# A two-layer transformer with routed experts on one core: the first expert matrix loaded in sixteen transfers, and the second layer's gate results spread over three PSUM banks

## The diff under test

Layer 0's first expert matrix comes in one transfer for each expert, issued when the two tiles that lay in its place have been projected, and TensorE waits for all of them together before the experts. In layer 1 (`nm` is 0 there) the transposed rows and logits of a tile go to one of three banks of `gps` in turn, and the counts to a bank of their own, `cps`. The waits change with it: the transposes of a tile wait for the logits of three tiles earlier, and the counts no longer wait for the next tile's logits but for the places of the group before. Layer 0 keeps its one bank and its waits.

```diff
-        gps = m.psum(c, tag + "gps", [P, 512])
+        banks = 1 if nm else 3
+        gps = m.psum(c, tag + "gps", [P, banks, 512])
+        cps = gps[:, 0, :] if nm else m.psum(c, tag + "cps", [P, 512])[:]
...
                 def turn_rows(i):
                     pe.wait_ge(t_ok, i + 1)
-                    if i >= 1:
-                        pe.wait_ge(lg_ok, i)
-                    if i > TG:
+                    if i >= banks:
+                        pe.wait_ge(lg_ok, i - banks + 1)
+                    if nm and i > TG:
                         pe.wait_ge(rb_ok, (i - 1) // TG)
                     for k in range(2):
-                        mm = pe.transpose(gps[0:DC, k * P:(k + 1) * P], tr[:, i % 8, k * DC:(k + 1) * DC], m.ident[:])
+                        mm = pe.transpose(gps[0:DC, i % banks, k * P:(k + 1) * P], tr[:, i % 8, k * DC:(k + 1) * DC], m.ident[:])
...
                 def count(g):
                     pe.wait_ge(sel_ok, g + 1)
-                    pe.wait_ge(lg_ok, min(TG * g + TG + 1, NT))
+                    if nm:
+                        pe.wait_ge(lg_ok, min(TG * g + TG + 1, NT))
+                    elif g >= 1:
+                        pe.wait_ge(rb_ok, g)
...
-                        mm = pe.matmul(gps[:, k * 64:k * 64 + TG * E], by[:], sel[:].rearrange("p t e -> p (t e)"),
+                        mm = pe.matmul(cps[:, k * 64:k * 64 + TG * E], by[:], sel[:].rearrange("p t e -> p (t e)"),
...
-                pe.wait_ge(w_in, 48)
+                pe.wait_ge(w_in, w_count)
...
-                sp.wait_ge(p_mm, E0 * 2 * 768 // (HP * P))
-                sp.dma_start(w1[0:DC], m.ins["w1_0"][0:DC]).then_inc(w_in, 16)
+                for e in range(E0):
+                    sp.wait_ge(p_mm, 2 * e + 2)
+                    sp.dma_start(w1[0:DC, e], m.ins["w1_0"][0:DC, e]).then_inc(w_in, 16)
                 sp.dma_start(w1[DC:DC + 1], m.ins["w1_0"][DC:DC + 1]).then_inc(w_in, 16)
```

More of the change, by code:

```diff
@@ L940, in gate @@
                     for k in range(2):
-                        mm = pe.matmul(gps[:, 256:256 + cols], tT[:, i % 2, k, :], gw[:, k, :], start=(k == 0), stop=(k == 1))
+                        mm = pe.matmul(gps[:, i % banks, 256:256 + cols], tT[:, i % 2, k, :], gw[:, k, :], start=(k == 0), stop=(k == 1))
                     mm.then_inc(gd_mm, 1)
@@ L996, in copy_rows @@
                         act.wait_ge(gd_mm, i - 1)
-                    act.activation(tT[:, i % 2], gps[0:DC, 0:2 * P].rearrange("p (c n) -> p c n", c=2), ACT.Copy).then_inc(tT_ok, 1)
+                    act.activation(tT[:, i % 2], gps[0:DC, i % banks, 0:2 * P].rearrange("p (c n) -> p c n", c=2), ACT.Copy).then_inc(tT_ok, 1)
                 def repeat(i):
@@ L1081, in logits @@
                     dve.wait_ge(gd_mm, i + 1)
-                    dve.tensor_tensor(G[:, i, :], gps[:, 256:256 + cols], gb[:], ALU.add).then_inc(lg_ok, 1)
+                    dve.tensor_tensor(G[:, i, :], gps[:, i % banks, 256:256 + cols], gb[:], ALU.add).then_inc(lg_ok, 1)
                 def choose(g):
@@ L1113, in places @@
                         link(dve.tensor_tensor(run[:, TG * g + k + 1, :], run[:, TG * g + k, :],
-                                               gps[:, 64 + k * E:64 + (k + 1) * E], ALU.add))
-                    dve.tensor_tensor(pos[:], run[:, t, :], gps[:, 0:TG * E].rearrange("p (t e) -> p t e", e=E),
+                                               cps[:, 64 + k * E:64 + (k + 1) * E], ALU.add))
+                    dve.tensor_tensor(pos[:], run[:, t, :], cps[:, 0:TG * E].rearrange("p (t e) -> p t e", e=E),
                                       ALU.add).then_inc(rb_ok, 1)
@@ L1250, in len_of, with experts @@
     return t[:].shape[1]
-def experts(m, tag, xs, E, C, gated, tiles, w1, w2, w_in, expert, at_row, w2_name=None, beside=None):
+def experts(m, tag, xs, E, C, gated, tiles, w1, w2, w_in, expert, at_row, w_count, w2_name=None, beside=None):
     I = C * P
@@ L2035, in model @@
                 w2 = m.sb(c, "w2_0", [P, E0, I0 // P, D])
-                experts(m, "x0", m.xs[0], E0, I0 // P, True, SLOT0, w1, w2, w_in, expert, at_row, "w2_0")
+                experts(m, "x0", m.xs[0], E0, I0 // P, True, SLOT0, w1, w2, w_in, expert, at_row, 16 * (E0 + 2), "w2_0")
             gather(m, "ga0", m.h, weight, comb, E0, K0, 0, stats)
@@ L2060, in model @@
                 green.start(G[:].rearrange("p t e -> p e t"), E1)
-            experts(m, "x1", m.xs[1], E1, I1 // P, False, SLOT1, w1, w2, w_in, expert, at_row,
+            experts(m, "x1", m.xs[1], E1, I1 // P, False, SLOT1, w1, w2, w_in, expert, at_row, 48,
                     beside=lambda dve, i, part: green.step(dve, 2 * i + part, part))
```

## The program it belongs to

```python
h = concatenate([tok(x), txt])
h = h + L0_attn(layernorm(h))          # pooled linear attention
h = h + L0_ffn(layernorm(h))
#   t = rmsnorm(x) * norm_scale
#   g = t @ gate_w.T + gate_b ; top_k(g, 4) ; softmax over the four
#   out = sum over chosen experts of weight * (swiglu(t @ mlp1 + b1) @ mlp2 + b2)
h = h + L1_attn(layernorm(h))          # quantised attention
h = h + L1_ffn(layernorm(h))
#   probs = softmax(x @ gate_w + gate_b) ; top_k(probs, 2), normalised
#   out = sum of weight * (gelu(x @ w1 + b1) @ w2 + b2), plus a spectral term
```

## The kernel as it stood

| | before |
|---|---|
| median of 3 runs | 3107.21 us |
| the profiled execution | 3104.51 us |
| its span | 3102.7 us |
| mean granted TensorE clock | 0.857 |
| TensorE busy | 2560.4 us (83%) |
| VectorE busy | 1673.8 us (54%) |
| ScalarE busy | 1119.4 us (36%) |
| GpSimd busy | 992.8 us (32%) |
| layer 0's first matrix, 9216 KB, from issue to landing | 48.8 us |
| its bias row, 96 KB | 49.8 us |

### One profiled run, no edit

How to read it: one execution, slowest core, us unless ns; L and a number is a source line. 1 busy time by engine, 2 the same in 40 slices (tenths; PEclk the granted TensorE clock), 3 DMA queues, 4 the chain that set the end, 5 groups by cost and what they waited for, 6 DMA issues and landing times. The chain is left out here.

```text
span 3102.7 us, 53844 instructions
## 1 busy us (share of the span) xinstructions
PE 2560.4 (83%) x14441; PEld 2027.2 (65%) x14442; DVE 1673.8 (54%) x4345; ACT 1119.4 (36%) x2283; POOL 992.8 (32%) x1145
## 2 busy tenths in 40 slices
PE   4997699958887887518999999985687676999996
PEld 2975599946766666406776777762676554777773
DVE  6785366624454455344555555549898654333335
ACT  2264233314444444213333333332575122333332
POOL 0044111135456666462222222220233562222220
PEclk6997799968888888658999999995898557999995
DMA  4973200069200000622111111116001411111104
GB/s 144 298 216 92 75 14 13 13 199 307 76 10 23 25 22 26 146 79 85 48 47 46 48 46 47 47 36 183 7 1 29 130 51 41 37 38 37 36 30 142
DMA packets 201609, 231.68 MB, mean 75 GB/s; under 512 B 18349, under 2 KB 186063, under 8 KB 200555
## 3 DMA queue, kind: packets, MB, share of 16 engines
q1 hardware_dynamic: 178956, 184.73, 21.2%
q0 software_dynamic: 21888, 44.97, 4.3%
q10 hardware_dynamic: 640, 0.39, 0.1%
HBM read 86.24 MB, written 143.36 MB: 74 GB/s over the span
## 5 line engine op out<-in xcount | busy, mean ns | idle before, releaser
L1346 PE MATMUL x0hps<-big,x0xT 96*128 (+1 forms) x1280 | 475.7, 494 | 0.0
L1317 POOL DMA_INDIRECT expert_out<-x0y,x0at x160 | 155.4, 972 | 492.8 <-ACT x0y L1413 254.4
L1205 POOL TENSOR_TENSOR d0rs<-d0ss,half 128x12 f32<-128x12 f32 x108 | 246.6, 2283 | 194.8 <-DVE d0ss L1037 193.9
L1346 PEld LDWEIGHTS x0hps<-big,x0xT 96*128 96x128 f32 (+1 forms) x1280 | 219.4, 191 | 93.5 <-issue 1.8
L1041 DVE TENSOR_TENSOR d0z<-d0y,d0rs 128x768 f32<-128x768 f32 x108 | 103.4, 957 | 318.4 <-POOL d0rs L1205 318.4
L901 PE MATMUL d0y<-mlp_w,big 128*128 128x128 f32 x1296 | 244.8, 336 | 0.0
L1346 PE MATMUL x1hps<-w,x1xT 97*128 (+1 forms) x640 | 235.6, 491 | 0.0
L901 PEld LDWEIGHTS d0y<-mlp_w,big 128*128 128x128 f32 x1296 | 197.0, 228 | 45.8 <-issue 45.8
L1420 DVE TENSOR_SCALAR region<-x0hps 128x384 f32<-128x384 f32 x160 | 89.2, 557 | 203.1 <-PE x0hps L1346 203.0
L983 ACT ACTIVATE d0sq<-d0y 128x384 f32<-128x384 f32 x216 | 106.1, 491 | 242.4 <-PE d0y L901 239.5
L1366 PEld LDWEIGHTS x0yps<-w,big 128*128 128x128 f32 x960 | 164.5, 189 | 44.1 <-issue 1.8
(11 more groups left out here) (400 smaller groups left out, 5385.2 us busy)
## 6 DMA issues: line engine op xcount, KB each, us to landing
slot_rows<-empty SPq DMA_DIRECT2D x111, 772.0 KB, 10.2
x0xin<-slot_rows SPq DMA_DIRECT2D x160, 96.5 KB, 1.9
w<-in_w SPq DMA_DIRECT2D x3, 4608.0 KB, 13.9
ga0g<-expert_out SPq DMA_DIRECT2D x36, 384.0 KB, 3.7
big<-in_w SPq DMA_DIRECT2D x1, 9216.0 KB, 48.8
x1xin<-slot_rows SPq DMA_DIRECT2D x80, 96.5 KB, 1.9
ga1g<-expert_out SPq DMA_DIRECT2D x36, 192.0 KB, 3.1
h<-h_in SPq DMA_DIRECT2D x1, 3456.0 KB, 9.6
```

The source lines that it names most:

```text
L1205: pool.tensor_tensor(rs[:, q % 4, :], ss[:, q % 4, :], m.half[:], ALU.pow).then_inc(rs_ok, 1)
L1317: pool.indirect_dma_start(out=m.ys, out_offset=bass.IndirectOffsetOnAxis(ap=at[:, s:s + 1], axis=0), in_=y[:, s % 2, :], in_offset=None).t ...
L1346: mm = pe.matmul(hps[:, s, half, 0:HW], xT[0:r, s, k, :], w1[0:r, e, k, half * HW:(half + 1) * HW], start=(k == 0), stop=(k == 1))
```

## Timing with the edit

Faster: a run takes 0.96% less time than it did.

The changed kernel takes 3074.56 us (median of 4 runs, 3070.99 to 3081.52), the kernel before 3105.53 us in the same comparison: a ratio of 0.9904, 95% interval 0.9882 to 0.9926, or 30 us less (23 to 37); the medians lie 31 us apart. The profiled execution took 3070.99 us, its span is 3069.2 us.

A forecast was written before the change was run, and what follows sets the result against it. It took the first layer's dispatch tail, behind a send stall on the path, as bound by GpSimd, and TensorE as setting the second layer's pace; 3107 - 23 - 7 = 3077 us, range 3067 to 3090.

The forecast's parts named there:

- the stall lies on the path: First layer's dispatch: GpSimd stands 26.55 us until a send lands, then issues without real pause; minus 23 us expected.
- a few microseconds stay, by the light steps: First layer's dispatch tail: some 3 us of stall stay, as TensorE's and VectorE's light steps may miss 6 us a tile.
- that the moment and the 50 us of full DMA engines make the stall: First layer: the single 9.4 MB load from 1258 holds the DMA engines, shared with row sends, 0.97 busy for 50 us.
- with sixteen pieces each takes about 3 us, one per two tiles, while GpSimd still has idle time: First layer's dispatch: the load spread in pieces over steps where GpSimd idles; only the last piece and bias row stay at 1258.
- the count of the second layer: Second layer's dispatch: counting in its own bank starts about 0.8 us sooner once in four tiles, nine times; minus 7 us.
- The nine: Second layer's dispatch: how many times the count was to start about 0.8 us sooner, making minus 7 us.
- three banks in turn bring nothing for an ordinary step: Second layer's dispatch: an ordinary step gains nothing, its chain being gate, projection, transpose, ScalarE's copy, gate, whatever the bank.
- the clock stays low: Both dispatch tails: the clock, 0.50 before the expert stage begins, was expected to stay low.

The follow-up runs named there:

- the gates alone: Against the kernel before: only the second layer's three banks and separate count bank, first expert matrix still in one transfer; 3098.68 us, ratio 0.9974.

## Afterwards

### Why the prediction was right on the time, and where its mechanism failed

Predicted were 3077 us, 30 us less; measured 3074.56 us, 31 us less between the medians, and the two parts alone gave 22.7 and 8.1 us.

**Main cause.** The gain comes from the first expert matrix: it used to be copied in runs of 96 KB per partition, in packets of 48 KB, on the DMA engines that also carry the row sends. Sends issued in that stretch took 34.4 us (median, up to 40.3) to land instead of 2.4 (ahead of the load, and in the changed kernel), GpSimd stood 26.55 us on its ring of two row buffers, and the rest of the first layer's dispatch, then bound by GpSimd, came 20 us later. Cut by expert, the runs are 6 KB, and the stall is gone. Four runs show it: the sixteen transfers alone, 22.7 us less; the load left out, 23.6 us less; two transfers of 4.7 MB with 6 KB runs at the old moment, 20.8 us less; sixteen transfers of 0.6 MB with 96 KB runs at the old moment, 63.6 us more, though these ran on about six DMA engines instead of sixteen.

**Right: the stall lies on the path.** The prediction held GpSimd's 26.55 us for lost, because from there it issues without pause to the end of the stage, and took 23 us of it as the gain. The traces give 106.5 us before and 86.4 us after from GpSimd's last power operation of the MLPs' normalisation to its last send. The prediction called that power operation GpSimd's last; a short one (1.67 us) follows within the sends and changes nothing of this.

**Right: a few microseconds stay, by the light steps.** The prediction left some 3 us of the 26.55; in the trace 20.1 came back and 6.4 stayed. The rest is a wait of 6.69 us for ScalarE's row copy, which in turn waited 8.41 us for TensorE's transposes. It stands at 7.1 us also in the kernel without any load, so no transfer is behind it.

**Wrong: that the moment and the 50 us of full DMA engines make the stall.** The step "with sixteen pieces each takes about 3 us, one per two tiles, while GpSimd still has idle time" explained the gain by spreading the bytes over the dense steps. (A spread transfer took 4.2 us from issue to landing.) With all sixteen issued at the old moment, one behind the other, the kernel took 23.0 us less than before, the same as when spread (22.7). With two large transfers at the old moment the DMA share was 0.97 as before and the sends landed within 9.8 us. The early start was worth nothing that can be measured; the length of a contiguous run, and with it of a packet, was worth all. The amount came out right since either mechanism takes away the same stall.

A count fits the measured landings. The queue that GpSimd's sends and stores go through has 21888 packets in 144 + 72 + 160 + 80 = 456 sends and stores, 48 each, or 3 for each of 16 DMA engines if they are spread evenly; the four sends of a tile are 12 on each. The load was 192 / 16 = 12 data packets on each engine in 48.8 us, 4.1 us apiece. If an engine takes a packet of the load before each of a send's, the four sends of one tile last as long as the load (an estimate, 49 us; measured up to 40.3 for a single send); with 6 KB packets an eighth of that, 6 us (measured 7.8 and 9.2, medians). The Trainium skill ("DMA: Bandwidth & Descriptors", "Queues, rings and completion order") says that each DMA engine takes its queues in turn and changes only at the end of a packet. By that rule, the landings agree: 34.4 us (median) beside 48 KB packets, 7.8 and 9.2 beside 6 KB packets, 2.4 with no load; the turn-taking itself shows in no row here. The same page of the Trainium skill ("Why a DMA increments its semaphore by 16 and not by 1") has a transfer use the largest number of engines, up to 16, that divides its slowest dimension: six for 6 partitions, and the trace of the run with 6 partitions in each transfer agrees, with a share of 0.40 where six of sixteen are 0.38.

**Right in kind, too large by the trace: the count of the second layer.** The prediction had the count, once in four tiles, wait about 0.8 us for the next tile's logits, nine times, 7 us in all. The wait was there and went. After, the count starts 0.06 us behind the selection instead of 0.91, and a group takes 15.7 us instead of 16.5. The projections, first to last, shrank by 5.7 us (143.3 to 137.6), but the experts start only 4.5 us earlier relative to them; so the 7 us were too many by the trace, where the times of the gates alone give 8.1 us with 4 to 12 as the interval. The nine was a slip: the last group has no next tile to wait for, which leaves eight. And behind the last projection more than one microsecond is given back: from its start to the first expert matmul it is 52.7 us before and 53.9 after, and 54.1 with the gates changed alone. Which wait takes it stays open. That three banks in turn bring nothing for an ordinary step was argued from the order of the chain and not tried alone.

**Right: the clock stays low.** Granted 0.50 in the tail of the first layer's dispatch before and after, 1.2 of 2.4 GHz, and 0.50 in the second layer's dispatch in both; the gain has no part from it.

**Not in the forecast:** 6.7 us of the two profiled executions' difference lie ahead of everything that the change touches, and runs of one kernel differ by as much; without them the two traces differ by 26.8 us, where 30 were forecast. That the sum was met within 2.5 us is partly luck.

### To carry to other kernels

When a bulk load runs beside small latency-bound transfers, ask how many contiguous bytes each of its packets holds before asking when it is issued: cutting it so that a run per partition is a few KB let the small ones through at no less bandwidth and the same moment. Cut along the free dimension, in pieces that keep all partitions; the cut by partitions, 6 in each piece, kept the long runs and lost DMA engines as well. And a gain of the predicted size does not prove the predicted mechanism: one run that undid only the early start told them apart.

### What the runs showed of the hardware

- Copies in 48 KB packets delayed sends from 2.4 us to a median of 34.4 us; the same bytes in 6 KB packets to 7.8 or 9.2 us, at 0.86 to 0.97 DMA share and no less bandwidth (206 GB/s in the window before, 231 and 230 with short runs).
- A 96 KB run per partition appears as two packets, a 6 KB run as one (208, 1792, 1568 packets, less 16 for each transfer's completion). With 6 partitions in a transfer, 6 are left for its completion: 288 = 16 * (12 + 6).
- Transfers of 6 partitions kept the DMA engines at 0.40 and 0.39 of their time in the first two stretches of 50 us, where 96 partitions reach 0.97.
- Spread transfers of 0.6 MB met sends in the dense steps without harm: from 900 to 1257 us the sends took 2.5 us to land (median) and 5.2 at most, against 2.4 and 4.3 with no transfer of the matrix in that time.
